# List rows stored as two fp16 halves and loaded by a transposing DMA in a mixture-of-experts stage

### What does this kernel compute?

```python
x = _layernorm(h)                                    # 12608 tokens x 192
logits = _gelu(x @ w1 + b1) @ w2 + b2                # 8 experts
routing = softmax(logits); topv, topi = top_k(routing, 2)
sparse = one_hot(topi) weighted by topv, normalised
z = _gelu(einsum('bsh,ehd->bsed', x, down_w) + down_b)   # 192 -> 256
expert_out = einsum('bsed,edh->bseh', z, up_w)           # 256 -> 192
moe_out = einsum('bseh,bse->bsh', expert_out, sparse)
return h + _layer_norm(x + moe_out, gamma, beta)
```

### What does the change do?

`project` writes z in float32 to a tile of its own, `zf` (one buffer instead of four). ScalarE casts its high halves into the rows to be scattered, twice (lists a and b), as 192 fp16 numbers. VectorE computes the low halves for the previous block in `low_halves` and copies them into the second list's row. A row stays 784 bytes: 384 fp16 halves, then the place number. `experts` loads the 384 halves of 256 rows with a transposing DMA into `[128, 3, 256]`, which the `down` matmuls read directly, and the place numbers with a second DMA of one word a row; VectorE, no longer GpSimd, converts them. The transposes by TensorE and the splits of z go. Nothing changes in `up`, in the gelu, or in the scatters.

```diff
@@ -1583,6 +1582,8 @@
     za = p.sb("z_rows_a", [128, Z, 4, ZW], F32, c)
     zb = p.sb("z_rows_b", [128, Z, 4, ZW], F32, c)
+    bpart = zb[0:KB, 0, :, 0:D // 2].bitcast(BF16)
+    zf = p.sb("z_rows", [128, 4, D], F32, c)
...
+    in_halves = lambda z, s, rows: z[0:rows, s].bitcast(F16)
...
@@ -1658,7 +1660,7 @@
         def body(n, s, i, nt):
-            pool.wait_ge(zbs, n + 1)
+            pool.wait_ge(los, 3 * n + 3)
             need_apart(pool, rb, RB * (n + 1), tick_p)
             for a, z in enumerate((za, zb)):
                 for t, rows in tiles(nt):
...
@@ -1687,18 +1689,20 @@
             store_rows(act, h2_out[s], dst, n, h2, s % 2, nt)
             act.wait_ge(nms, n + 1)
-            need(act, zt, n - 3)
-            need(act, sent[s], 128 * i)
+            need(act, zt, n)
+            need(act, los, 3 * n)
             for t, rows in tiles(nt):
                 at = bass.ds(4 * n + t, 1)
-                ins = act.activation(za[0:rows, s, t, 0:D], h2[0:rows, s % 2, t], ACT.Identity, scale=p.rstd2[0:rows, at],
+                ins = act.activation(zf[0:rows, t], h2[0:rows, s % 2, t], ACT.Identity, scale=p.rstd2[0:rows, at],
                                      bias=p.nmr2[0:rows, at])
             ins.then_inc(zs, 1)
+            need(act, sent[s], 128 * i)
             for a, z in enumerate((za, zb)):
                 act.copy(z[:, s, :, D:D + 1].rearrange("p t o -> p (t o)"), place[:, a, cols])
             act.wait_ge(zs, n + 1)
-            act.copy(zb[0:nt, s, :, 0:D], za[0:nt, s, :, 0:D]).then_inc(zbs, 1)
+            for z in (za, zb):
+                act.copy(in_halves(z, s, nt)[:, :, 0:D], zf[0:nt]).then_inc(his, 1)
             act.wait_ge(zt, n + 1)
             need(act, gh, n)
             act.copy(zt0[:, 0:m], pt[:, 0, 0:m]).then_inc(ztc, 1)
...
@@ -1763,8 +1767,8 @@
             pe.wait_ge(zs, n + 1)
             need(pe, ztc, 2 * n)
             for t, rows in tiles(nt):
-                nc.tensor.transpose(pt[:, 0, t * rows:(t + 1) * rows], za[0:rows, s, t, 0:128], p.idf[0:rows, 0:rows])
-                last = nc.tensor.transpose(pt[0:D1, 1, t * rows:(t + 1) * rows], za[0:rows, s, t, 128:D], p.idf[0:rows, 0:rows])
+                nc.tensor.transpose(pt[:, 0, t * rows:(t + 1) * rows], zf[0:rows, t, 0:128], p.idf[0:rows, 0:rows])
+                last = nc.tensor.transpose(pt[0:D1, 1, t * rows:(t + 1) * rows], zf[0:rows, t, 128:D], p.idf[0:rows, 0:rows])
             last.then_inc(zt, 1)
         blocks(pe, body, Z)
         gate(NBLK, LASTP)
...
@@ -1828,6 +1832,16 @@
             dve.tensor_tensor(seen[:, (s + 1) % 2], seen[:, s % 2], here[:], ALU.add).then_inc(added, 1)
             dve.wait_ge(ra, RA * n + 10 + more)
+        def low_halves(n, s, nt):
+            a, b = in_halves(za, s, nt), in_halves(zb, s, nt)
+            f = zf[0:nt]
+            dve.wait_ge(his, 2 * n + 2)
+            dve.tensor_tensor(a[:, :, D:256], f[:, :, 128:D], a[:, :, 128:D], ALU.subtract).then_inc(los, 1)
+            dve.tensor_tensor(a[:, :, 256:2 * D], f[:, :, 0:128], a[:, :, 0:128], ALU.subtract).then_inc(los, 1)
+            dve.wait_ge(los, 3 * n + 2)
+            dve.tensor_copy(b[:, :, D:2 * D], a[:, :, D:2 * D]).then_inc(los, 1)
         def index(n, s, i, nt):
             dve.wait_ge(pre, n + 1)
...
@@ -1885,6 +1899,8 @@
             if nt == 128:
                 quantise(n + 1, s + 1, BLK)
+            if not is_block(n, [0]):
+                low_halves(n - 1, (s - 1) % Z, 128)
             dve.wait_ge(rs, n + 1)
             at = bass.ds(4 * n, 4)
             dve.reciprocal(p.rstd2[:, at], dev[:, b]).then_inc(rcp, 1)
...
@@ -1898,6 +1914,7 @@
         blocks(dve, body, Z)
         choose(NBLK - 1, 1, 128)
         index(NBLK - 1, Z - 1, NBLK // Z - 1, 128)
+        low_halves(NBLK, 0, LASTP)
         choose(NBLK, 0, LASTP)
         index(NBLK, 0, NBLK // Z, LASTP)
         dve.wait_ge(rb, RB * (NBLK + 1))
...
@@ -2055,35 +2071,25 @@
     nc = p.nc
     T = TROWS // 128
-    G = ZB = 3
-    NEXT = 2
-    zin = p.zin = p.far(far, "z_tile", [128, R, T, 256], F32)
+    G = 3
+    zin = p.far(far, "z_t_halves", [128, R, 3, TROWS], F16)
+    placed = p.far(far, "row_places_f", [128, R, T], F32)
     to = p.far(far, "row_places", [128, R, T], I32)
-    zh = p.far(far, "z_hi", [128, ZB, 2, TROWS], F16)
-    zl = p.far(far, "z_lo", [128, ZB, TROWS], F16)
     g = p.far(far, "g", [128, 2, 2, TROWS], F32)
     gh = p.far(far, "g_hi", [128, G, 2, TROWS], F16)
     gl = p.far(far, "g_lo", [128, G, 2, TROWS], F16)
     y = p.far(far, "y_tile", [128, R, T, D], F32)
-    pt = [p.ps(f"zt{k}", [128, 2, TROWS], F32, c) for k in range(ZB)]
     pd = [p.ps(f"dn{k}", [128, 2, TROWS], F32, c) for k in range(2)]
     pu = [p.ps(f"up{k}", [128, T, TROWS], F32, c) for k in range(2)]
-    (zt, zhs, zls, dn, gs, ghs, gls, up, ys, pl, tick_p, tick_s) = p.sems(
-        p.ctx, "h", "zt zhs zls dn gs ghs gls up ys pl tick_p tick_s")
+    (dn, gs, ghs, gls, up, ys, pl, tick_p, tick_s, tick_v) = p.sems(
+        p.ctx, "h", "dn gs ghs gls up ys pl tick_p tick_s tick_v")
     z_in = p.sems(p.ctx, "h", " ".join(f"z_in{k}" for k in range(R)))
+    place_in = p.sems(p.ctx, "h", " ".join(f"place_in{k}" for k in range(R)))
     sent = p.sems(p.ctx, "h", " ".join(f"sent{k}" for k in range(R)))
     NB = NTILES // R
     p.summed = sent
-    def in_advance(step, i, k, last):
-        if k + NEXT < R:
-            step(i, k + NEXT)
-        elif not last:
-            step(i + 1, k + NEXT - R)
     def sync(sp):
-        sp.wait_ge(p.cleared, 1)
         sp.wait_ge(p.tabled, 1)
         sp.wait_ge(p.padded, 16 * 9)
         sp.wait_ge(p.sent[0], 128 * (NBLK // 4) + 128)
...
@@ -2094,68 +2100,45 @@
             for k in range(R):
                 j = R * i + k
                 start = sp.value_load(p.trow[0:1, bass.ds(j, 1)], min_val=0, max_val=ZROWS - TROWS)
-                need_apart(sp, zt, j + 1 - R, tick_s)
+                rows = p.zs[bass.ds(start, TROWS), :]
+                need_apart(sp, dn, j + 1 - R, tick_s)
+                sp.dma_start(zin[:, k], rows[:, 0:D].bitcast(F16), transpose=True).then_inc(z_in[k], 16)
                 need_apart(sp, pl, j + 1 - R, tick_s)
-                sp.dma_start(zin[:, k, :, 0:ZW], p.zs[bass.ds(start, TROWS), :].rearrange("(p t) d -> p t d", t=T)).then_inc(z_in[k], 16)
+                with nc.allow_non_contiguous_dma("a word of every row"):
+                    sp.dma_start(placed[:, k].rearrange("p (t o) -> p t o", o=1),
+                                 rows[:, D:D + 1].rearrange("(t p) o -> p t o", p=128)).then_inc(place_in[k], 16)
         repeat(sp, NB, body)
     def gpsimd(pool):
-        def places(i, k):
-            need_apart(pool, z_in[k], 16 * i + 16, tick_p)
-            need_apart(pool, sent[k], 16 * T * i, tick_p)
-            pool.tensor_copy(to[:, k], zin[:, k, :, D:D + 1].rearrange("p t o -> p (t o)")).then_inc(pl, 1)
-        def send(i, k):
-            j = R * i + k
-            need_apart(pool, ys, j + 1, tick_p)
-            need_apart(pool, pl, j + 1, tick_p)
-            for t in range(T):
-                pool.indirect_dma_start(p.yD[:, :], bass.IndirectOffsetOnAxis(ap=to[:, k, t:t + 1].bitcast(U32), axis=0),
-                                        y[:, k, t, :], None, bounds_check=last_row, oob_is_err=False).then_inc(sent[k], 16)
-        AHEAD = R - 2
         last_row = pool.alloc_register("last_sum_row")
         pool.reg_mov(last_row, 2 * YROWS - 1)
-        for k in range(AHEAD):
-            places(0, k)
         def body(i, last):
             for k in range(R):
-                if k + AHEAD < R:
-                    places(i, k + AHEAD)
-                elif not last:
-                    places(i + 1, k + AHEAD - R)
-                send(i, k)
+                j = R * i + k
+                need_apart(pool, ys, j + 1, tick_p)
+                need_apart(pool, pl, j + 1, tick_p)
+                for t in range(T):
+                    pool.indirect_dma_start(p.yD[:, :], bass.IndirectOffsetOnAxis(ap=to[:, k, t:t + 1].bitcast(U32), axis=0),
+                                            y[:, k, t, :], None, bounds_check=last_row, oob_is_err=False).then_inc(sent[k], 16)
         repeat(pool, NB, body)
     def tensor(pe):
-        def rows_in(i, k):
-            j = R * i + k
-            pe.wait_ge(z_in[k], 16 * i + 16)
-            need(pe, zls, 2 * (j + 1 - ZB))
-            for t in range(T):
-                cols = slice(t * 128, (t + 1) * 128)
-                nc.tensor.transpose(pt[k % ZB][:, 0, cols], zin[:, k, t, 0:128], p.idf[:])
-                last = nc.tensor.transpose(pt[k % ZB][:, 1, cols], zin[:, k, t, 128:256], p.idf[:])
-            last.then_inc(zt, 1)
         def down(i, k, e):
             j = R * i + k
             b = k % 2
-            pe.wait_ge(zls, 2 * j + 2)
+            pe.wait_ge(z_in[k], 16 * i + 16)
             need(pe, gs, 2 * (j - 1))
             for m in range(2):
                 o = pd[b][:, m]
```

(46 more changed lines are left out.)

### Where does the old version spend its time?

How to read it: one execution, slowest core, us unless ns; L and a number is a source line. 1 busy time by engine, 2 the same in 40 slices (tenths; PEclk the granted TensorE clock), 3 DMA queues, 4 the chain that set the end, 5 groups by cost and what they waited for, 6 DMA issues and landing times. The chain is left out here.

```text
span 2127.7 us, 49630 instructions
## 1 busy us (share of the span) xinstructions
PE 1550.7 (73%) x12363; PEld 1023.3 (48%) x12364; DVE 1432.7 (67%) x3566; ACT 1359.6 (64%) x3779; POOL 1072.7 (50%) x1957
## 2 busy tenths in 40 slices
PE   6999989666565556647888677666637878788686
PEld 6999954211111111123444344333326767677586
DVE  3555568888888888955666666666665555455598
ACT  2333357299899999968999665555524445344686
POOL 2333346355445445525555435665645656656554
PEclk9999979755555555555555555555559989889799
DMA  7646200022222222235444353333333333434496
GB/s 295 277 188 257 81 26 1 26 85 81 74 84 81 72 84 82 86 69 141 141 142 149 114 154 120 120 120 120 106 102 109 106 102 101 113 105 127 166 331 214
DMA packets 128143, 263.34 MB, mean 124 GB/s; under 512 B 28308, under 2 KB 71587, under 8 KB 123496
## 3 DMA queue, kind: packets, MB, share of 16 engines
q1 hardware_dynamic: 99568, 202.16, 29.6%
q0 software_dynamic: 19840, 39.17, 5.3%
q10 hardware_dynamic: 8596, 20.52, 2.7%
HBM read 149.17 MB, written 108.01 MB: 121 GB/s over the span
## 5 line engine op out<-in xcount | busy, mean ns | idle before, releaser
L1045 ACT ACTIVATE exps_summed<-s,neg_shift 128x197 f32<-128x197 f32 x928 | 382.6, 442 | 40.2 <-POOL neg_shift L912 35.7
L2116 POOL DMA_INDIRECT expert_sums<-y_tile,row_places x216 | 217.9, 1009 | 158.1 <-ACT y_tile L2216 100.7
L1082 DVE TENSOR_REDUCE score_max<-s 128x788 f32 (+3 forms) x320 | 283.9, 890 | 14.6 <-PE s L982 7.8
L1450 ACT ACTIVATE exps<-st,scalars 128x788 f32<-128x788 f32 (+1 forms) x320 | 246.3, 894 | 16.3 <-PE st L1359 16.3
L401 PE MATMUL mm<-w_tok,x_transposed 128*128 128x192 f32 x1176 | 208.9, 328 | 1.0 <-ACT x_transposed L361 1.0
L1045 ACT ACTIVATION_READ_ACCUMULATOR exps_summed<-s,neg_shift (+1 forms) x928 | 206.9, 223 | 0.0
L401 PEld LDWEIGHTS mm<-w_tok,x_transposed 128*128 128x128 f32 x1176 | 190.4, 191 | 1.4 <-ACT x_transposed L361 1.4
L361 ACT COPY x_transposed<-tp 128x768 f32<-128x768 f32 x98 | 78.1, 798 | 176.0 <-PE tp L393 176.0
L1270 POOL TENSOR_SCALAR probs<-exps 128x788 bf16<-128x788 f32 (+1 forms) x160 | 130.0, 819 | 101.9 <-ACT exps L1450 101.8
L385 POOL TENSOR_SCALAR x_patches<-x_tile 128x768 f32<-128x768 f32 x98 | 81.5, 832 | 187.6 <-PE tp L393 171.8
L982 PE MATMUL s<-k_int,qk_int 16*128 16x197 bf16 x768 | 98.7, 354 | 103.6 <-ACT exps_summed L1045 86.2
(11 more groups left out here) (418 smaller groups left out, 4631.1 us busy)
## 6 DMA issues: line engine op xcount, KB each, us to landing
x_tile<-in_x SPq DMA_DIRECT2D x21, 1792.0 KB, 10.9
z_tile<-listed_rows SPq DMA_DIRECT2D x108, 196.0 KB
v_ints<-v_slots SPq DMA_DIRECT2D x32, 480.0 KB, 2.6
v_slots_in<-v_ints SPq DMA_DIRECT2D x32, 480.0 KB, 3.6
q_ints<-qk_int SPq DMA_DIRECT2D x32, 295.5 KB, 2.6
k_ints<-k_int SPq DMA_DIRECT2D x32, 295.5 KB, 2.5
q_shifted<-q_ints SPq DMA_DIRECT2D x32, 295.5 KB, 3.7
k_ones<-k_ints SPq DMA_DIRECT2D x32, 295.5 KB, 4.4
```

Of the source, the lines that this page charges most:

```text
L1045: act.activation(gone[:, w % 2, k], ps[(turn + w) % 3][:, k, 0:SEQ], ACT.Exp, scale=alpha, bias=nb[:, s, to:to + 1], accum_out=p.lsum[:, b ...
L1082: dve.tensor_reduce(columns(m, u), src, op=ALU.max, axis=AXL.X).then_inc(max_done, 1)
L1450: act.activation(ex[:, v % 4, 0:size(u)], src, ACT.Exp, scale=alpha, bias=p.col(C_LNSA)).then_inc(e_ready, 1)
L2116: pool.indirect_dma_start(p.yD[:, :], bass.IndirectOffsetOnAxis(ap=to[:, k, t:t + 1].bitcast(U32), axis=0), y[:, k, t, :], None, bounds_ch ...
```

### How fast was the old version?

| | |
|---|---|
| time, median of 3 (range) | 2127.34 us (2125.57 to 2127.51) |
| the profiled execution's own time | 2129.44 us |
| span of the profile | 2127.7 us |
| TensorE matmul (PE) busy | 1550.7 us, 73% |
| VectorE (DVE) busy | 1432.7 us, 67% |
| ScalarE (ACT) busy | 1359.6 us, 64% |
| GpSimd (POOL) busy | 1072.7 us, 50% |
| mean granted clock of TensorE | 0.692 of full speed |
| DMA | 263.34 MB, mean 124 GB/s |

### What happened to the run time?

The edit hardly moved the run time (+0.28%).

The kernel with the change takes 2131.31 us (median of 25 executions, 2126.31 to 2139.6), the kernel before 2125.41 us (26 executions, 2118.39 to 2131.93). The ratio is 1.0028 with a 95% interval of 1.002 to 1.0037: slower by about 6 us. The profiled spans, 2131.4 us against 2127.7 us, differ by 3.7 us.

The account below looks back on a forecast made before the run. The prediction took one loop through several engines to bound the projection and TensorE to pace the experts: 2127 + 37 - 70 = 2094 us, between 2055 and 2240, with chances of 0.58 faster, 0.04 within 0.2%, 0.38 slower.

Parts of the forecast that it names:

- the 70 us that were expected: Experts: a tile falls from 3.56 us to about 2.9 us, 108 x 0.65 = -70 us.
- TensorE paces, so its 1.09 us of transposes and its 0.27 us of waits go off the tile: Experts: TensorE sets 3.56 us a tile; four float32 transposes (1.09 us) and the wait ahead of them (0.27 us) go.
- a floor of 2.49 us: Experts: GpSimd's two scatters take 2.49 us a tile and, with the loop's turns, hold up what remains, about 2.9 us.
- pieces are served slowly, at 4.5 us a tile: Experts, strongest opposite case: slow transposing load, 4.5 us a tile instead of 3.56, +100 us, about 2265 us; slower overall 0.38.
- 1.5 us of VectorE's time in each of 25 blocks, +37 us: Projection: `low_halves` ahead of the reciprocal delays normalisation, choice and transposes by about 1.5 us a block, +37 us.
- the place numbers found room on VectorE: Experts: place numbers move to a load of 4-byte pieces and to VectorE, which has room, 28 of 50 us busy.
- ScalarE's second copy: Projection: ScalarE's extra copy runs while TensorE transposes and costs nothing.

### Why was the prediction wrong?

The prediction was 2094 us and faster; measured were 2131.31 us and slower by 0.28%.

**Main cause, measured.** TensorE did not pace the experts. With two scatters a tile, both kernels run at about 3.6 us a tile (3.66 before, 3.55 after) because of GpSimd's indirect scatters and what goes along with them in the queues of TensorE and SyncE, not because of matmuls. With one scatter left out per tile and nothing else changed in the experts, the old kernel went from 3.66 to 2.51 us a tile and took 2007.32 us, 0.9412 of its time. Of the 123.4 us that its loop over the tiles lost, 73.5 us were idle gaps of TensorE that waited for nothing that the profile shows, and 49.9 us were longer busy time, at a granted clock of 0.90 instead of 1.00. The new kernel, with the same cut, went from 3.55 to 2.95 us. So work taken off TensorE had nothing to shorten: of the 70 us that were expected, 11.3 us came.

**The step that failed: "TensorE paces, so its 1.09 us of transposes and its 0.27 us of waits go off the tile".** The evidence for it was 41.84 us busy of 50. The other 8 us were read as slack of the loop, and the scatters as a floor of 2.49 us, their busy time and the gaps between them. The 0.27 us of waits was no wait of a tile: of the 29.1 us behind it, 25.1 us are the single wait for the first load of all, before the loop runs (start us, us, idle time before it in brackets):

```profile
1583.73 0.47 PE L2142 MATMUL zt<-ident_f,z_tile 128*128 128x128 f32 x1 [25.11 <-DMA z_tile<-listed_rows]
```

Two things were missed. First, a share of 84% isn't an engine that paces: with one scatter a tile TensorE is busy 100.00 of 100 us, with 26 matmuls in 2.51 us, and that is what pacing looks like. Of the old 3.66 us TensorE's work at that clock was 2.51 us, and the rest was time lost. Second, the scatters cost more than GpSimd's own time. From the fourth scatter in a row on TensorE's instructions often come in steps of about 0.7 us or twice that: in the old kernel it stands idle without a visible wait for 5% of the time of the first scatter of a row and for 79% of the sixth's. An instruction that only works on registers, ahead of a tile's first `down` matmul, takes at most 0.19 us with one scatter a tile, and up to 0.70 us with two, in the old kernel as in the new one. The granted clock falls along with it, to 0.88 of full speed in the old kernel between 1640 and 1740 us where it is 1.00 with one scatter. What was expected of the old kernel with one scatter before it ran, 2045 to 2075 us, made the same mistake once more.

**A second limit that the change brought, not in the sum.** SyncE now issues two DMAs a tile. The transposing one keeps it for 1.24 us, the one for the place numbers for 0.4 us, and with the address and the waits that is 2.6 us a tile at its best and 2.95 us in steady state. Before, it had one issue and ran 24 us ahead. The prediction asked only how fast the transfer is. Beside two scatters a tile SyncE is slowed as well: in 200 us of the experts its queue has 64 gaps of over 0.5 us, 45 us in all, and none with one scatter. TensorE's idle time in the new kernel is accordingly 81.4 of 103.8 us ahead of the first matmul of a tile, which waits for the load. With one scatter a tile, the new kernel takes 2.95 us a tile (2069.26 us in all) and the old one 2.51 us (2007.32 us); with the place numbers issued by ScalarE the new one takes 2.30 us (1985.92 us). So the removal of the transposes is worth 0.21 us a tile with the scatters halved and one issue a tile on SyncE, and the second issue on SyncE more than eats it. In the kernel as changed, with its two scatters, taking this limit away alone is no help: with the second issue moved to ScalarE SyncE ran ahead again, and the kernel took 2157.66 us, 1.0118 of the time before.

**The transposing load itself was right.** The forecast held it possible that pieces are served slowly, at 4.5 us a tile. In the trace the 768 packets of 256 B of a tile's load are served within 1.25 us (median), and with a plain load of the same bytes in its place, in packets of 768 B, within 1.15 us. That kernel took 1.0034 of the time before, against 1.0028. The Trainium skill, "Advanced Engine Details and Errata", section "X-Bar Transpose (TRN2)", says that "TRN2 transpose DMAs are as fast as regular DMAs"; the trace agrees to within a tenth of a microsecond a load, for the transfer. Its issue is not as cheap: 1.24 us, against 0.55 us for the plain load of the same bytes and 0.4 us for the small plain DMA beside it (medians).

**The projection: right operations, wrong consequence.** Expected were 1.5 us of VectorE's time in each of 25 blocks, +37 us. The three operations took 1.44 us, and a block took 13.35 us instead of 13.26 us. The prediction saw that the reciprocal follows them at once, and took that for the critical loop; it did not look 6 us further, where VectorE waited 2.4 to 3.6 us for the counts in every block of the loop. The delay went into that wait, of which about 2.1 us are left in most blocks and nothing at the turn of the loop. Leaving the low halves out in 17 of 25 blocks gained nothing (2149.56 us, 1.0076).

**What the projection did lose came with the length of the loop's code.** At each turn of the loop of four blocks VectorE now stands still for 5.7 us, where it was 0.57 us, while instructions are loaded; the block at the turn takes 16.6 us instead of 13.8 us, and a part of that comes back in the block behind it (11.3 us instead of 12.8 us), so that four blocks take 54.5 to 56.0 us instead of 52.8 to 53.0 us. Five idle instructions a block in the old kernel brought the same stall and +9.6 us (2136.98 us, 1.0045, interval 1.0033 to 1.0057), without any of the change. From the first `position` to the first `down` matmul the kernels with the short loop took 339 and 342 us, the old kernel with the five idle instructions 347 us, and the six with the change 342 to 357 us. In the profiled execution of the changed kernel most of the 10.8 us by which its experts started later stood in the planning of the lists (28.2 us against 13.8 us), not in the projection; in the five profiles of its variants the planning took 14 to 19 us and the projection was longer. These profiles scatter by 15 us in this stretch with the loop all but the same, so the longer loop is shown as a cause by the old kernel's run with it, but its share of the 10.8 us is not. The Trainium skill, "Runtime: NRT & Kernel Launch", section "Instruction fetch mechanics", says: "A taken branch whose target isn't in the current 2-page window forces a DMA fetch of the target page before execution can continue — an ifetch stall." The trace agrees: 117 packets on the instruction queue instead of 97, and the stall at the turns alone, with 268 or more records a turn but not with 259.

**What held:** the place numbers found room on VectorE (23.9 us for 108 conversions), and ScalarE's second copy does not show in the block's time.

**The sum as it is:** +10.8 us ahead of the experts, -11.3 us in their tiles, +4.2 us from the last `down` matmul to the last scatter, +3.7 us in the profiles and about +6 us in the medians.

**Open:** what in the scatters slows the queues of TensorE and SyncE. The runs halved the scatters, and with them GpSimd's instructions, the packets and the bytes at once; the timing in the trace ties the steps to rows of scatters, and no run took these apart. A row of scatters is not enough by itself, as the planning of the lists shows. There too GpSimd sends scatter after scatter, 0.30 us apart, in both kernels. Eight small additions of VectorE took 1.52 us beside them in the old kernel, and in the new one 9.26 us, most of them 1.40 us apart, twice the step of 0.7 us:

```profile
1560.19 1.52 DVE L1981 TENSOR_TENSOR list_ends<-list_ends,list_tiles 128x1 f32<-128x1 f32 x8
```

```profile
1566.47 0.16 DVE L1998 TENSOR_TENSOR list_ends<-list_ends,list_tiles 128x1 f32<-128x1 f32 x1 [1.29 <-DVE list_ends L1996]
...
1567.87 0.16 DVE L1998 TENSOR_TENSOR list_ends<-list_ends,list_tiles 128x1 f32<-128x1 f32 x1 [1.24 <-DVE list_ends L1998]
```

So the slow planning of that one execution looks like the same slowing, and why it came there and in none of the other eight profiles is open.

### What carries over to other kernels?

Before counting on an engine's freed time, ask whether that engine was full in the stretch: 84% busy with a granted clock under 1.00 and "issue" gaps that grow along a row of another engine's indirect DMAs is not full, and halving the suspected work of the other engine shows the true limit in one run. When loads get more numerous or change kind, add up what each issue costs the engine that issues them, and compare that with the time of a tile, beside the rate of the transfer. Before dividing a group's waiting time by its count, look whether one wait before the loop makes up most of it. A few instructions added to the body of a loop can cost more by making every turn load instructions anew than by their own time; look for a new idle gap at the turns.

### What was not expected of the hardware?

- Issuing a transposing DMA of 256 rows of 384 fp16 numbers holds the issuing engine's queue for 1.24 us (median); a plain DMA of the same bytes holds it for 0.55 us, one of 256 words for about 0.4 us.
- Indirect scatters of 128 rows take GpSimd 0.98 us each, 0.30 us apart, and where four or more follow each other in the experts, instructions of TensorE and SyncE often come about 0.7 us or 1.4 us apart. Taking out 108 of 216 such scatters shortened the old kernel by 127 us.
- A loop body of 259 queue records on VectorE turns without a stall (0.57 us of idle time), one of 268 to 277 records with more than 5 us.
